# Row maxima of head pairs 1 to 3 from both halves of TensorE's array, with copies that hold the two heads exchanged, and new orders of work

## The edit

For pairs 1 to 3, a maximum tile's second matmul reads its queries and keys from a copy that has the two heads exchanged in their partitions, so that the tile's two matmuls lie on different halves of the array's rows. The copies (one f16 row of queries, half a row of keys) are made by DMA on SyncE's queue, four transfers for each pair, into parts of `xo` and `qk` that are idle at that time. Pair 0 stays as it was. The first product with the values waits for the value tile of its own index and no longer for the last. The lists of the four engines have the same steps in a new order; on ScalarE "lift" moves from behind e2.0 to the head of the list.

```diff
--- before.py
+++ after.py
@@ -82,50 +82,50 @@
 
 
 PE_ORDER = order("""
-    qkh0.0 qkh1.0 qkh0.1 qk0.0 qk1.0 qk0.1 m0.0 m0.1 m0.2 m0.3 v0 m0.4 m0.5 m0.6 m0.7 v1 ct0 m1.0 m1.1 v2 s0.0 s0.1
-    s0.2 s0.3 m1.2 qkh1.1 m1.3 qk1.1 v3 m1.4 s0.4 m1.5 pv0.0 m1.6 m1.7 pv0.2 s0.5 pv0.1 ct1 s0.6 m2.0 qkh0.2 m2.1
-    qk0.2 s0.7 pv0.3 pv0.5 s1.0 m2.2 pv0.4 s1.1 s1.2 m2.3 m2.4 pv0.6 s1.3 qkh1.2 m2.5 qk1.2 pv0.7 s1.4 pv1.0 m2.6
-    m2.7 s1.5 pv1.2 m3.0 pv1.1 s1.6 ct2 pv1.3 s1.7 m3.1 qkh0.3 m3.2 qk0.3 pv1.5 s2.0 pv1.4 m3.3 s2.1 s2.2 pv1.6 m3.4
...
-    pv4.1 s4.6 pv4.3 m5.7 rb2 s4.7 ct5 pv4.5 m6.0 m6.1 pv4.4 m6.2 pv4.6 s5.0 s5.1 s5.2 m6.3 pv4.7 s5.3 lot0 m6.4
-    pv5.0 m6.5 lot1 m6.6 pv5.2 s5.4 m6.7 s5.5 lot2 pv5.1 m7.0 ct6 m7.1 pv5.3 lot3 rb3 lot4 s5.6 s5.7 pv5.5 m7.2 m7.3
...
+    qkh0.0 qkh1.0 qkh0.1 qk0.0 qk1.0 qk0.1 m0.0 v0 m0.1 m0.2 v1 m0.3 m0.4 m0.5 m0.6 m0.7 v2 ct0 m1.0 m1.1 qkh1.1
+    qk1.1 s0.0 s0.1 s0.2 s0.3 m1.2 s0.4 m1.3 pv0.0 m1.4 m1.5 s0.5 pv0.2 m1.6 v3 m1.7 m2.0 pv0.1 pv0.3 ct1 m2.1 s0.6
+    s0.7 qkh0.2 m2.2 qk0.2 qkh1.2 qk1.2 m2.3 pv0.5 s1.0 pv0.4 s1.1 s1.2 m2.4 pv0.6 s1.3 pv0.7 m2.5 s1.4 m2.6 pv1.0
+    m2.7 s1.5 pv1.2 m3.0 s1.6 pv1.1 ct2 m3.1 pv1.3 s1.7 m3.2 qkh0.3 m3.3 qk0.3 pv1.5 s2.0 pv1.4 m3.4 s2.1 m3.5 pv1.6
+    s2.2 m3.6 qkh1.3 m3.7 qk1.3 s2.3 pv1.7 pv2.0 s2.4 s2.5 ct3 pv2.2 m4.0 m4.1 pv2.1 s2.6 s2.7 pv2.3 m4.2 rb0 pv2.5
...
+    s4.5 pv4.1 ct5 s4.6 s4.7 rb2 m6.0 m6.1 pv4.3 pv4.5 m6.2 m6.3 pv4.4 s5.0 s5.1 m6.4 pv4.6 s5.2 lot0 s5.3 pv4.7
+    m6.5 s5.4 m6.6 pv5.0 m6.7 lot1 m7.0 pv5.2 ct6 s5.5 pv5.1 m7.1 lot2 m7.2 pv5.3 s5.6 s5.7 rb3 lot3 pv5.5 m7.3 lot4
...
 DVE_ORDER = order("""
-    qk0.0 qk1.0 m0.0 qk0.1 m0.1 m0.2 m0.3 v0 m0.4 m0.5 m0.6 m0.7 v1 m1.0 m1.1 v2 s0.0 s0.2 s0.3 m1.2 m1.3 qk1.1 v3
-    m1.4 m1.5 m1.6 m1.7 s0.5 s0.6 m2.0 m2.1 qk0.2 s0.7 s1.0 m2.2 s1.2 m2.3 m2.4 s1.3 m2.5 qk1.2 m2.6 m2.7 s1.5 m3.0
-    s1.6 s1.7 m3.1 m3.2 qk0.3 s2.0 m3.3 s2.2 ot0 m3.4 rb0 m3.5 m3.6 s2.3 qk1.3 m3.7 m4.0 m4.1 s2.5 m4.2 s2.6 s2.7
...
+    qk0.0 qk1.0 m0.0 qk0.1 v0 m0.1 m0.2 v1 m0.3 m0.4 m0.5 m0.6 m0.7 v2 m1.0 m1.1 qk1.1 s0.0 s0.2 s0.3 m1.2 m1.3 m1.4
+    m1.5 m1.6 s0.5 v3 m1.7 m2.0 m2.1 s0.6 s0.7 qk0.2 m2.2 m2.3 qk1.2 s1.0 s1.2 m2.4 s1.3 m2.5 m2.6 m2.7 s1.5 m3.0
+    s1.6 m3.1 s1.7 m3.2 m3.3 qk0.3 s2.0 m3.4 m3.5 s2.2 ot0 m3.6 m3.7 qk1.3 s2.3 s2.5 m4.0 m4.1 s2.6 s2.7 m4.2 rb0
...
 ACT_ORDER = order("""
-    qk0.0 qk1.0 qk0.1 ct0 s0.1 e0.0 e0.2 qk1.1 e0.3 s0.4 e0.1 ct1 e0.5 e0.6 qk0.2 e0.4 e0.7 s1.1 e1.0 e1.2 e1.1
-    qk1.2 s1.4 sums0 e1.3 e1.5 ct2 e1.4 qk0.3 e1.6 s2.1 e2.0 lift e1.7 e2.2 qk1.3 e2.3 s2.4 e2.1 ct3 e2.5 e2.4
...
+    lift qk0.0 qk1.0 qk0.1 ct0 qk1.1 s0.1 e0.0 s0.4 e0.2 e0.3 e0.4 e0.1 ct1 e0.5 qk0.2 qk1.2 e0.7 e0.6 s1.1 e1.0
+    e1.2 s1.4 sums0 e1.3 e1.1 ct2 e1.5 e1.6 e1.4 qk0.3 s2.1 e2.0 e1.7 e2.2 qk1.3 e2.1 s2.4 ct3 sums1 e2.3 e2.5 e2.4
+    parts0 e2.6 e2.7 s3.1 e3.0 e3.2 e3.1 s3.4 e3.3 ct4 e3.5 sums2 e3.6 e3.4 e3.7 s4.1 parts1 e4.0 e4.2 e4.1 s4.4
...
@@ -270,6 +270,8 @@
 
     xs = [[zp_flat[:, KC * N + f * HALF:KC * N + (f + 1) * HALF] for f in range(2)],
           [room[:, PAIRS * C + FK * C // 2:raw_cols][:, 0:HALF]] * 2]
+    swapped = [None, *(xo[:, p, :].bitcast(F16)[:, 0:3 * HALF] for p in (2, 3)),
+               qk[:, 0, :, :].rearrange("p s n -> p (s n)")[:, 0:3 * HALF]]
     fold = xn[:, :, :, :].rearrange("p s k n -> p (s k n)").bitcast(F32)[:, raw_cols // 2:raw_cols // 2 + BLOCK * FOLD]\
         .rearrange("p (k n) -> p k n", n=FOLD)
     y = bias[:, :, :, :].rearrange("p s h n -> p (s h n)")[:, 0:FK * N].rearrange("p (f k n) -> p k f n", f=2, n=HALF)
@@ -301,6 +303,7 @@
     pre_ready = [sem(f"pre_ready{i}") for i in range(2)]
     raw_in = [sem(f"raw_in{i}") for i in range(2)]
     bias_in = [sem(f"bias_in{p}") for p in range(PAIRS)]
+    swap_in = [sem(f"swap_in{p}") for p in range(PAIRS)]
     max_in = [sem(f"max_in{i}") for i in range(2)]
 
     def taken(eng, tile):
@@ -466,7 +469,18 @@
             sp.wait_ge(S["pool_added"], sum(at <= (u, NT - 1) for at in POOLED))
             load_bias(sp, p, range(RT))
 
+        def swap_heads(p):
+
+            sp.wait_ge(S["qh_ready"], 2 * (p + 1))
+            for hh in range(2):
+                to, a = seat(1 - hh), seat(hh)
+                sp.dma_start(swapped[p][to, 0:N], qk[a, p, QH, :]).then_inc(swap_in[p], 16)
+                sp.dma_start(swapped[p][to, N:], qk[a, p, KH, half(1)]).then_inc(swap_in[p], 16)
+
+        swap_heads(1)
+        swap_heads(2)
         next_bias(2)
+        swap_heads(3)
         load_weights(0)
         next_bias(3)
         load_weights(1)
@@ -663,9 +677,14 @@
                 pe.wait_ge(S["qh_ready"], 2 * (p + 1))
             buf, done = taken(pe, ("m", u, n))
             at = N - (f * HT2 + i + 1) * P
+            if n == 0 and p > 0:
+                pe.wait_ge(swap_in[p], 64)
             for e in range(2):
-                last = nc.tensor.matmul(buf[:, half(e)], qk[seat(hh), p, QH, at:at + P], qk[seat(hh), p, KH, half(e)],
-                                        start=True, stop=True)
+                if e == 0 or p == 0:
+                    queries, keys = qk[seat(hh), p, QH, at:at + P], qk[seat(hh), p, KH, half(e)]
+                else:
+                    queries, keys = swapped[p][seat(1 - hh), at:at + P], swapped[p][seat(1 - hh), N:]
+                last = nc.tensor.matmul(buf[:, half(e)], queries, keys, start=True, stop=True)
             last.then_inc(done, 1)
 
         def turn_maxima(u):
@@ -694,9 +713,10 @@
                 if u == 0:
                     pe.wait_ge(S["ones"], 1)
                     pe.wait_ge(S["tab_ready"], 2)
-                    read(pe, ("v", NT // 2 - 1))
                 if u >= 2:
                     pe.wait_ge(S["osb_ready"], u - 1)
+            if u == 0:
+                read(pe, ("v", j // 2))
             for hh in range(2):
                 last = nc.tensor.matmul(acc[SEAT * hh:SEAT * (hh + 1), f, :], v[:, j, 2 * p + hh, :],
                                         zp[:, (u * NT + j) % Z, hh, :], start=first, stop=last_one)
```

More of the change, by code:

```diff
@@ L84 @@
 PE_ORDER = order("""
-    qkh0.0 qkh1.0 qkh0.1 qk0.0 qk1.0 qk0.1 m0.0 m0.1 m0.2 m0.3 v0 m0.4 m0.5 m0.6 m0.7 v1 ct0 m1.0 m1.1 v2 s0.0 s0.1
-    s0.2 s0.3 m1.2 qkh1.1 m1.3 qk1.1 v3 m1.4 s0.4 m1.5 pv0.0 m1.6 m1.7 pv0.2 s0.5 pv0.1 ct1 s0.6 m2.0 qkh0.2 m2.1
-    qk0.2 s0.7 pv0.3 pv0.5 s1.0 m2.2 pv0.4 s1.1 s1.2 m2.3 m2.4 pv0.6 s1.3 qkh1.2 m2.5 qk1.2 pv0.7 s1.4 pv1.0 m2.6
-    m2.7 s1.5 pv1.2 m3.0 pv1.1 s1.6 ct2 pv1.3 s1.7 m3.1 qkh0.3 m3.2 qk0.3 pv1.5 s2.0 pv1.4 m3.3 s2.1 s2.2 pv1.6 m3.4
-    rb0 m3.5 s2.3 qkh1.3 m3.6 qk1.3 pv1.7 pv2.0 m3.7 s2.4 m4.0 pv2.2 ct3 m4.1 m4.2 s2.5 pv2.1 s2.6 pv2.3 s2.7 m4.3
@@ L90 @@
-    pv2.5 m4.4 pv2.4 s3.0 s3.1 s3.2 pv2.6 m4.5 s3.3 pv2.7 s3.4 m4.6 pv3.0 m4.7 s3.5 pv3.2 m5.0 rb1 pv3.1 ct4 s3.6
-    s3.7 pv3.3 m5.1 pv3.5 m5.2 s4.0 s4.1 pv3.4 s4.2 s4.3 pv3.6 s4.4 pv3.7 m5.3 pv4.0 gsum0 m5.4 m5.5 pv4.2 m5.6 s4.5
-    pv4.1 s4.6 pv4.3 m5.7 rb2 s4.7 ct5 pv4.5 m6.0 m6.1 pv4.4 m6.2 pv4.6 s5.0 s5.1 s5.2 m6.3 pv4.7 s5.3 lot0 m6.4
-    pv5.0 m6.5 lot1 m6.6 pv5.2 s5.4 m6.7 s5.5 lot2 pv5.1 m7.0 ct6 m7.1 pv5.3 lot3 rb3 lot4 s5.6 s5.7 pv5.5 m7.2 m7.3
-    pv5.4 lot5 m7.4 pv5.6 s6.0 s6.1 s6.2 s6.3 s6.4 pv5.7 m7.5 pv6.0 pv6.2 gsum1 s6.5 m7.6 rb4 pv6.1 m7.7 pv6.3 s6.6
@@ L95 @@
[L95 to L98, removed]
-DVE_ORDER = order("""
-    qk0.0 qk1.0 m0.0 qk0.1 m0.1 m0.2 m0.3 v0 m0.4 m0.5 m0.6 m0.7 v1 m1.0 m1.1 v2 s0.0 s0.2 s0.3 m1.2 m1.3 qk1.1 v3
-    m1.4 m1.5 m1.6 m1.7 s0.5 s0.6 m2.0 m2.1 qk0.2 s0.7 s1.0 m2.2 s1.2 m2.3 m2.4 s1.3 m2.5 qk1.2 m2.6 m2.7 s1.5 m3.0
-    s1.6 s1.7 m3.1 m3.2 qk0.3 s2.0 m3.3 s2.2 ot0 m3.4 rb0 m3.5 m3.6 s2.3 qk1.3 m3.7 m4.0 m4.1 s2.5 m4.2 s2.6 s2.7
[L104 to L111, removed]
@@ L113 @@
-ACT_ORDER = order("""
-    qk0.0 qk1.0 qk0.1 ct0 s0.1 e0.0 e0.2 qk1.1 e0.3 s0.4 e0.1 ct1 e0.5 e0.6 qk0.2 e0.4 e0.7 s1.1 e1.0 e1.2 e1.1
-    qk1.2 s1.4 sums0 e1.3 e1.5 ct2 e1.4 qk0.3 e1.6 s2.1 e2.0 lift e1.7 e2.2 qk1.3 e2.3 s2.4 e2.1 ct3 e2.5 e2.4
[L116 to L124, removed]
@@ new lines @@
+    m4.3 s3.0 pv2.4 m4.4 s3.1 s3.2 pv2.6 m4.5 pv2.7 m4.6 s3.3 m4.7 pv3.0 s3.4 m5.0 pv3.2 m5.1 s3.5 pv3.1 ct4 s3.6
+    s3.7 rb1 m5.2 pv3.3 m5.3 pv3.5 s4.0 pv3.4 m5.4 s4.1 s4.2 m5.5 pv3.6 s4.3 s4.4 pv3.7 gsum0 pv4.0 m5.6 pv4.2 m5.7
+    s4.5 pv4.1 ct5 s4.6 s4.7 rb2 m6.0 m6.1 pv4.3 pv4.5 m6.2 m6.3 pv4.4 s5.0 s5.1 m6.4 pv4.6 s5.2 lot0 s5.3 pv4.7
+    m6.5 s5.4 m6.6 pv5.0 m6.7 lot1 m7.0 pv5.2 ct6 s5.5 pv5.1 m7.1 lot2 m7.2 pv5.3 s5.6 s5.7 rb3 lot3 pv5.5 m7.3 lot4
+    m7.4 pv5.4 m7.5 s6.0 s6.1 pv5.6 s6.2 lot5 s6.3 pv5.7 m7.6 pv6.0 s6.4 pv6.2 gsum1 m7.7 rb4 s6.5 pv6.1 ct7 s6.6
@@ new lines @@
+    pv6.3 s6.7 pv6.5 rb5 pv6.4 s7.0 s7.1 s7.2 pv6.6 pv6.7 s7.3 s7.4 s7.5 lot6 pv7.0 pa0.0 pa1.0 pa2.0 rb6 pv7.2
+    pv7.1 s7.6 pv7.3 pb0.0 pb1.0 pb2.0 s7.7 pv7.5 lot7 pv7.4 mean1.0 lot8 pv7.6 lot9 pv7.7 pa0.1 var1.0 lot10 ot7
+    lot11 rstd1.0 rb7 pa1.1 pa2.1 pb0.1 pb1.1 pb2.1 fa0.0 fa1.0 mean1.1 fa2.0 fa3.0 fa4.0 fa5.0 var1.1 fa6.0 fa7.0
```

(29 more changed lines are left out.)

## The program it belongs to

```python
# the attention
qkv = (tokens @ qkv_w + qkv_b).reshape(b, n, 3, NUM_HEADS, HEAD_DIM)
attn = jnp.einsum('bhnd,bhmd->bhnm', q * scale, k)
attn = attn + _relative_bias(h, w, mlp_w1, mlp_b1, mlp_w2, mlp_b2)[None]
attn = jax.nn.softmax(attn, axis=-1)
out = jnp.einsum('bhnm,bhmd->bhnd', attn, v)
out = out.transpose(0, 2, 1, 3).reshape(b, n, c)
out = out @ proj_w + proj_b
# the block
x = x + _L0_conv_ref(_ln_c(x), ...)
t = _to_tokens(x)
t = t + _L0_ffn_ref(_ln_t(t), ...)
```

## The kernel as it stood

| | |
|---|---|
| median of 3 runs | 360.99 us (360.23 to 384.14) |
| profiled execution, its own time | 360.44 us |
| its span, slowest core | 358.6 us (cores 355.6 to 358.6) |
| TensorE busy | 313.8 us, 88% |
| VectorE busy | 274.4 us, 77% |
| ScalarE busy | 195.4 us, 54% |
| GpSimd busy | 105.1 us, 29% |
| chain that ended last | TensorE 61%, DMA 14%, VectorE 11%, ScalarE 7% |

### One profiled run, no edit

How to read it: one execution, slowest core, us unless ns; L and a number is a source line. 1 busy time by engine, 2 the same in 40 slices (tenths; PEclk the granted TensorE clock), 3 DMA queues, 4 the chain that set the end, 5 groups by cost and what they waited for, 6 DMA issues and landing times.

```text
span 358.6 us, 4560 instructions; the slowest of 8 cores (355.6 to 358.6 us)
## 1 busy us (share of the span) xinstructions
PE 313.8 (88%) x1720; PEld 126.0 (35%) x1720; DVE 274.4 (77%) x405; ACT 195.4 (54%) x254; POOL 105.1 (29%) x96
## 2 busy tenths in 40 slices
PE   0559968999999998999899999789999999999960
PEld 0117323442332331232232333134355554544450
DVE  6987777769668676887899889744818776599956
ACT  3646330164454374566688777886562565597030
POOL 6805520022022022088902888164002010000001
PEclk9995998999999999899999999999989999999995
DMA  5919999100000793804973700000000000000004
GB/s 152 242 17 226 238 211 195 7 0 1 2 0 1 163 206 70 260 6 94 206 138 92 240 3 0 1 2 2 0 0 2 0 2 0 1 3 0 0 2 175
DMA packets 11942, 26.51 MB, mean 74 GB/s; under 512 B 6864, under 2 KB 8912, under 8 KB 10896
## 3 DMA queue, kind: packets, MB, share of 16 engines
q1 hardware_dynamic: 9472, 23.96, 28.3%
q10 hardware_dynamic: 2448, 2.26, 2.8%
HBM read 24.47 MB, written 1.70 MB: 73 GB/s over the span
## 4 chain that ended last, share of the span: by engine, by line
PE 61%; DMA 14%; DVE 11%; ACT 7%; issue 4%; SPq 2%; ACTq 1%; DVEq 0%
DMA bias<-tab 12%; PE acc L701 10%; PE ring L796 9%; PE ring L768 9%; PE ring L685 7%; PE ring L635 6%; PE ring L748 5%; PE ring L667 4%; PE ring L655 4%; PE acc L592 2%; DMA bias<-L_conv_mlp_b 2%; DVE ring L1072 2%; ACT xn L923 2%; ACT zp L885 2%; DVE zp L1079 2%
## 5 line engine op out<-in xcount | busy, mean ns | idle before, releaser
L1072 DVE CUSTOM_DVE_ANT_1 ring<-ring,bias 128x1024 f32<-128x1024 f32 x64 | 77.6, 1238 | 11.5 <-PE ring L667 8.6
L885 ACT ACTIVATE zp<-zp 128x1024 f32<-128x1024 f32 x64 | 66.0, 1048 | 24.2 <-DVE zp L1079 11.2
L701 PE MATMUL acc<-zp,v 128*64 128x512 f32 x256 | 69.3, 623 | 2.2 <-ACT zp L885 2.2
L569 POOL TENSOR_TENSOR zp<-zp,bias 128x1024 f32<-128x1024 f32 x16 | 37.8, 2365 | 108.0 <-ACT zp L878 108.0
L1079 DVE TENSOR_TENSOR zp<-ring,bias 128x1024 f32<-128x1024 f32 x48 | 57.7, 1218 | 10.8 <-PE ring L685 9.7
L685 PE MATMUL ring<-qk 64*128 64x512 f16 x384 | 53.1, 382 | 0.5 <-DVE zp L1079 0.2
L667 PE MATMUL ring<-qk 64*128 64x512 f16 x128 | 35.2, 380 | 7.1 <-DVE cm L1072 2.5
L635 PE MATMUL ring<-xn,room 128*128 128x512 f16 x144 | 34.2, 386 | 0.7 <-DVE xn L373 0.7
L768 PE MATMUL ring<-xn,room 128*128 128x512 f16 x144 | 31.7, 379 | 0.0
L685 PEld LDWEIGHTS ring<-qk 64*128 64x128 f16 x384 | 16.7, 94 | 38.0 <-issue 13.4
L878 ACT ACTIVATE zp<-ring 128x1024 f32<-128x1024 f32 x16 | 16.4, 1022 | 18.7 <-PE ring L685 17.0
(11 more groups left out here) (149 smaller groups left out, 423.0 us busy)
## 6 DMA issues: line engine op xcount, KB each, us to landing
bias<-tab SPq DMA_DIRECT2D x14, 952.0 KB, 18.4
room<-L_ffn_W SPq DMA_DIRECT2D x2, 2304.0 KB, 11.0
bias<-tab ACTq DMA_DIRECT2D x2, 952.0 KB, 16.1
room<-L_conv_qkv_w SPq DMA_DIRECT2D x1, 1728.0 KB, 12.5
t<-x SPq DMA_DIRECT2D x3, 512.0 KB, 6.7
out<-t SPq DMA_DIRECT2D x5, 256.0 KB, 2.2
qk<-L_conv_proj_w SPq DMA_DIRECT2D x2, 288.0 KB, 4.8
qk<-ct ACTq DMA_DIRECT2D x16, 1.0 KB
```

What stands on the lines that cost most here:

```text
L569: nc.gpsimd.tensor_tensor(scores, scores, score_bias(u, j), ALU.add).then_inc(S["pool_added"], 1)
L701: last = nc.tensor.matmul(acc[SEAT * hh:SEAT * (hh + 1), f, :], v[:, j, 2 * p + hh, :], zp[:, (u * NT + j) % Z, hh, :], start=first, stop= ...
L885: nc.scalar.activation(probs(u, j), probs(u, j), ACT.Exp, scale=SCALE).then_inc(S["p_ready"], 1)
L1072: nc.vector.tensor_tensor_reduce(out=image(buf[:, :]), in0=image(buf[:, :]), in1=max_bias(u, hh, i), scale=1.0, scalar=-3.0e38, op0=ALU.ad ...
```

## Timing with the edit

Run time went up by 5.0%.

The changed kernel takes 378.89 us (median of 4 runs, 378.49 to 379.3). The ratio to the kernel before is 1.0497, 95% interval 1.0473 to 1.0521: 18 us slower. The medians of this document count executions in the chip's slower state where there were any, the ratios leave them out. Its profiled execution has a span of 376.5 us on the slowest core, core 5.

The account below looks back on a forecast made before the run. The prediction took the order lists, with ScalarE's lift waiting for late biases, to decide more than the matmuls: 361 us before, plus 23 delay, plus 1 clock, minus 6 matmul gain, gives 379 us, range 372 to 386.

Parts of the forecast that it names:

- The queue holds lift, and lift holds everything: ScalarE's list head: lift waits for late biases landing at 65 or 66 us; first evacuation starts near 69 us, 24 late.
- The pause stops TensorE and VectorE too: After the six half projections: the first maxima need the late evacuation, three ring buffers are full, so both engines stand still.
- The size of the delay, 23 us and 1 us for the clock: Start of the maxima: small waits absorb part of the 24 us, leaving 23 us, plus 1 us for a lower clock afterwards.
- 13 us less matmul work: Maxima of pairs 1 to 3 on TensorE: 96 matmuls each save 137 ns, from 275 to the scores' 138 ns.
- Of it 6 us reach the end: Whole kernel: about half of TensorE's 13 us saving shortens the time; VectorE's unchanged work and bias-table loads limit it.
- bias tables bound two stretches: Chain: stretches of 21.23 and 20.54 us belong to loads of the next bias tables, which faster matmuls don't shorten.
- The copies have slack: Copies of queries and keys for the exchanged maxima: they leave well before their maxima; no time was added for them.

Follow-up runs that it names:

- e2: Not a run: part of e2.0, an exponential step in ScalarE's list, behind which lift stood in the kernel before; no time of its own as a run.

## Looking back

### Why the prediction was right, and where a term was off

**The queue holds lift, and lift holds everything: right, and this is the main cause.** The prediction said that lift, now first on ScalarE, waits for three small bias vectors that SyncE's queue carries behind the bias tables, so that the first evacuation of queries and keys starts near 69 us. It started at 69.05 us instead of 44.56: ScalarE was idle for 24.39 us until the last vector landed, and lift itself then took 3.23 us. Runs show it from three sides: with lift put back behind the exponential e2.0 and nothing else altered the changed kernel takes 354.02 us instead of 378.89; with lift alone moved ahead in the kernel before it takes 384.26 us instead of 360.5; with lift left at the head but its three vectors issued ahead of the tables it takes 354.12 us. The wait for the vectors is thus worth 24 to 25 us, more than the whole loss of 18 us. They are 1.5 to 6 KB each, and landed 34.3 to 34.8 us after their issue, against 6.3 to 9.5 us when they were issued behind the 1.7 MB of projection weights but ahead of the tables. By the Trainium skill, "DMA: Bandwidth & Descriptors", section "Queues, rings and completion order", descriptors are consumed in ring order on each DMA engine, while completion is not first in, first out for each issuing engine. The trace agrees with the first half: the vectors of 1.5 to 6 KB took 34 us to land behind the six table loads issued ahead of them.

**The pause stops TensorE and VectorE too: right.** The first maximum was to wait for the evacuation, with the other steps behind it in TensorE's list and all three ring buffers full. TensorE's first maximum starts at 71.69 us after 23.39 us idle, 23.35 us later than the 48.34 us of before. VectorE had 27.94 us idle.

**The size of the delay, 23 us and 1 us for the clock: right in sum.** The wait shifted the start by 24.5 us. The three evacuations then ran back to back in 3.10 us, where before each had waited for its own projection and the three took 5.0 us (44.56 to 49.57), so some 1.9 us came back at once, 1.1 us of it by the first maximum. The clock took about as much: after the pause the granted clock was 0.50 from 69 to 76 us, which is the lower level of 1.2 GHz, and the first maximum tile took 1.01 us and the first value tile 5.00 us; with lift put back these two took 0.60 and 3.10 us. That is 2.3 us where the prediction had 1. The windows of the changed kernel, all engines (columns: window, its length, PE, PEld, DVE, ACT and POOL busy, granted clock, DMA share, GB/s):

```profile
69.00:76.00 7.00, 4.22 (x13) 1.62 (x14) 4.91 (x5) 3.15 (x4) 0.00 (x0) 0.50 0.00 1
76.00:90.00 14.00, 11.09 (x53) 4.64 (x52) 10.35 (x18) 0.00 (x0) 0.00 (x0) 0.87 0.00 0
```

**13 us less matmul work: too large.** The prediction took for a maximum matmul on alternating halves the 138 ns of a score matmul. The maxima's line really fell from 35.25 to 26.19 us (with lift put back), 9.1 us. The cause is the short group. A maximum tile of before, in the timeline:

```profile
59.09 0.60 PE L667 MATMUL ring<-qk 64*128 64x512 f16 x2 [0.58 <-DVE v L1059]
```

A maximum tile and a score tile of the kernel with lift put back:

```profile
113.03 0.39 PE L687 MATMUL ring<-qk 64*128 64x512 f16 x1
113.04 0.39 PE L687 MATMUL ring<-xo 64*128 64x512 f16 x1
...
114.36 0.82 PE L704 MATMUL ring<-qk 64*128 64x512 f16 x6
```

The two matmuls now start 10 ns apart and end together, so the overlap is complete, and the tile still takes 0.39 us of the former 0.60. It saves one step of 0.21 us and keeps the whole duration of its last matmul; 48 tiles give 10 us. A score tile has three steps for its six matmuls and spreads that over them, 0.82 us / 6 = 137 ns. By the Trainium skill, "TensorE: Matmul & The Clock Gate", section "Single matmul latency", a single bf16 matmul over 128 rows with N columns takes about (398 + N)/2.4 ns at the full clock; for 512 columns that makes 379 ns, an estimate by the page's formula. The trace agrees, with a mean of 380 ns for the f16 maximum matmuls of the kernel before, over 64 rows.

**Of it 6 us reach the end: right in size, but partly by luck, as the step behind it failed.** With lift put back the change gains 360.5 - 354.02 = 6.5 us. But it isn't the matmuls' gain alone. With the exchanged matmuls and their copies in the old orders the kernel took 360.84 us, no gain in the time. With the new orders alone, together with their later wait for the value tiles, it took 358.10 us, 2.4 us less, and with both 354.02 us, 4.1 us less again (2.6 and 4.5 us by the ratios). The prediction credited shorter matmuls by themselves with the whole 6 us, and that step failed: in the time they gave 4.1 us, and only in the new orders, and the other 2.4 us came from the orders, for which the prediction's sum has no term.

In the old orders TensorE had 8.6 us less to do, and two places are seen where that went. At the first maxima of pair 2, VectorE waited 2.93 us for a bias table and TensorE 2.85 us behind it, against 1.92 and 1.41 us before, so 1.4 us went there. And the slowest cores had a lower granted clock, 0.946 or 0.951 in each of eight executions against 0.960 or 0.961 in nine of twelve before. Cores with a clock of 0.956 to 0.962 did gain, 2.4 us on average (357.2 to 354.8 us). The same comparison in the new orders gives 3.9 us (354.3 to 350.4 us, from nine and six cores), so the orders matter at a like clock too, though less than the times of the slowest cores suggest. Where the rest went in the old orders was not followed.

That bias tables bound two stretches held: their pieces of the chain were 21.23 and 20.54 us before, and 20.02 and 20.69 after.

**The copies have slack: right.** For pair 1 they were issued from 98.35 us and landed in 2.3 us (the larger ones), and the first tile that reads a copy ran at 111.4 us. For pair 3 they took 7.6 us, and no wait of TensorE for a copy stands in the trace. With the copies in the old orders the kernel was no slower, 1.0004 (0.9988 to 1.0019).

### What to carry to other kernels

When a step moves in an engine's list, look for what it waits for and when that lands, not at what it costs: 3.2 us of work held 25 us because its 9 KB stood behind bias tables on a queue. Such small inputs belong ahead of the large loads, after which the place of the step hardly matters. And price a pair of matmuls made concurrent from the steps that it saves, not from the mean of a longer group, and expect only a part at the end, more of it once the order of work has been fitted to the shorter step. When the time is that of the slowest core, compare cores at a like granted clock too: a gain of 2.4 us was hidden here by more cores at a lower one.

### What the runs showed that was not expected

- An issue can block SyncE itself: the instruction that issues a vector of 1.5 KB was held for 33.19 us, and the vector landed 1.6 us after the issue ended. With the vectors issued ahead of the tables, the following issue (flag) went out at 29.05 us instead of 64.31.
- The same copies and matmuls changed the time by nothing in one order of work and by 4.1 us in another, though TensorE is about as busy from 60 to 240 us in both, 164.89 and 165.56 us of 180. At a like granted clock the two gains were 2.4 and 3.9 us.
